# Routed experts in blocks of 128 slots, with each block's up weights copied into one of two fixed tiles

## The diff under test

A block has 128 slots in place of 256, and the fixed number of blocks is 39; the tail is 6 blocks of 128 rows. Only the down weights of the eight experts (1 MB each) stay in SBUF. The up weights of a block (1 MB) are copied by SyncE's queue from DRAM into one of two tiles at fixed addresses, once the up products of the block two before have ended. The up products thus have constant addresses, and the down products still take theirs from a register.

```diff
-RB = 2 * P
+RB = P
 ROUTED = (T * TOPK + E * (RB - 1)) // RB
-TAIL = 3
+TAIL = 6
...
+NUP, NDOWN = 2 * KC * F, 2 * NF * D
...
-def up_products(pe, p_h, w, w0, xT, half):
+def up_products(pe, p_h, w, xT, half):
...
-                last = pe.matmul(p_h[:, f * rows:(f + 1) * rows], w[:, ds(w0 + UP + (wp * KC + k) * F + f * P, P)],
+                last = pe.matmul(p_h[:, f * rows:(f + 1) * rows], w[:, (wp * KC + k) * F + f * P:(wp * KC + k) * F + (f + 1) * P],
...
+def up_load(sp, m, block_expert, b, r):
+
+    e = sp.value_load(block_expert[0:1, ds(b, 1)], min_val=0, max_val=E - 1)
+    sp.dma_start(m.w_up[:, r], m.w_img.rearrange("e p n -> (e p) n")[ds(sp.snap(e * P), P), UP:UP + NUP]
+                 ).then_inc(m.s_wu[r], 16)
...
                 for e in range(E):
-                    sp.dma_start(w_sb[:, e, :], m.w_img[e]).then_inc(s_w[e], 16)
+                    sp.dma_start(w_sb[:, e, :], m.w_img[e, :, DOWN:DOWN + NDOWN]).then_inc(s_w[e], 16)
...
+                sp.wait_ge(s_list, 1)
+                for b in range(2):
+                    up_load(sp, m, block_expert, b, b)
...
-    BESIDE = 4
+    BESIDE = 2
...
-        p_x = m.pb("p_x", [P, 2, 2 * KC * RB], BF16, st)
+        p_x = m.pb("p_x", [P, 2, 2 * CH], BF16, st)[:, :, 0:2 * KC * RB]
...
+                def next_up(b, r):
+                    sp.wait_ge(s_up, 2 * b + 2)
+                    up_load(sp, m, block_expert, b + 2, r)
...
                 with sp.Fori(0, (ROUTED - 3) // 2) as q:
                     for r in range(2):
                         b = 2 * q + 1 + r
+                        next_up(b, 1 - r)
                         sp.wait_ge(s_xt, b + 3)
                         load(b + 4, 1 - r)
                         store(b - 1, r)
...
-                def up(b, r, w0, first=False):
+                def up(b, r, nth, first=False):
                     pe.wait_ge(s_xT, b + 1)
+                    if nth is not shared:
+                        pe.wait_ge(m.s_wu[r], 16 * (nth + 1))
...
                 with pe.Fori(0, PAIRS) as q:
-                    before = weights_of(2 * q + 1)
                     for r in range(2):
                         b = 2 * q + 2 + r
-                        w0 = weights_of(b)
-                        up(b, r, w0)
+                        up(b, r, q + 1)
+                        before = weights_of(b - 1)
                         transposes(b + 2, r, q + 2)
                         down(b - 1, 1 - r, before)
-                        before = w0
...
-                        for tiles in range(tiles, tiles + BESIDE):
-                            combine(tiles)
-                        tiles += 1
+                        if b > ROUTED + 1:
+                            for t in range(tiles, tiles + BESIDE):
+                                combine(t)
+                            tiles += BESIDE
```

More of the change, by code:

```diff
@@ L1074, in down_products @@
                 last = pe.matmul(p_y[:, a, 0:D], hT[:, hp, f * rows + a * P:f * rows + (a + 1) * P],
-                                 w[:, ds(w0 + DOWN + (wp * NF + f) * D, D)],
+                                 w[:, ds(w0 + (wp * NF + f) * D, D)],
                                  start=(f == 0 and n == 0), stop=(f == NF - 1 and n == 2))
     return last
+def up_load(sp, m, block_expert, b, r):
+    e = sp.value_load(block_expert[0:1, ds(b, 1)], min_val=0, max_val=E - 1)
+    sp.dma_start(m.w_up[:, r], m.w_img.rearrange("e p n -> (e p) n")[ds(sp.snap(e * P), P), UP:UP + NUP]
+                 ).then_inc(m.s_wu[r], 16)
 def shared_expert_phase(nc, m, w_sb, s_w, slot_idx, gates, block_expert):
@@ L1119, in shared_expert_phase @@
         s_xs, s_sc = m.sem("shared_rows_out", st), m.sem("rows_scattered", st)
+        s_list = m.sem("blocks_listed", st)
         s_xt, s_xT, s_up = m.sem("x6_transposed", st), m.sem("xT6_ready", st), m.sem("up6_done", st)
@@ L1122, in shared_expert_phase @@
         s_dn, s_add = m.sem("down6_done", st), m.sem("shared_added", st)
-        w, w0 = m.w_shared, 0
+        w = m.w_shared
         with nc.Block() as block:
@@ L1184, in _ @@
                         for half in range(2):
-                            up_products(pe, p_h[:, b % 2], w, w0, xT[:, b % 2], half).then_inc(s_up, 1)
+                            up_products(pe, p_h[:, b % 2], w[:, UP:UP + NUP], xT[:, b % 2], half).then_inc(s_up, 1)
                     if b + 2 < SHARED:
@@ L1194, in _ @@
                             pe.wait_ge(s_hl, 2 * (b - 1) + half + 1)
-                            last = down_products(pe, p_y[:, (b - 1) % 2:(b - 1) % 2 + 1], w, w0, hT[:, (b - 1) % 2], half)
+                            last = down_products(pe, p_y[:, (b - 1) % 2:(b - 1) % 2 + 1], w, DOWN, hT[:, (b - 1) % 2], half)
                         last.then_inc(s_dn, 1)
@@ L1266, in list_blocks @@
                     link(v.tensor_scalar(blk_f[:], blk_f[:], float(E - 1), None, ALU.min))
-                    link(v.tensor_copy(block_expert[:], blk_f[:]))
+                    v.tensor_copy(block_expert[:], blk_f[:]).then_inc(s_list, 1)
                 def copy_xT(b):
@@ L1311, in routed_experts_phase @@
     REST = 2 + 2 * PAIRS
-    BESIDE = 4
-    assert ROUTED % 2 == 1 and TAIL >= 2
+    BESIDE = 2
+    assert ROUTED % 2 == 1 and TAIL >= 2 and (TAIL - 1) * BESIDE <= SHARED
     with ExitStack() as st:
@@ L1317, in routed_experts_phase @@
         h32 = m.sb("h32", [P, NF * RB], F32, st)
-        assert NT * 2 * D == 2 * 2 * NF * RB
-        hT = m.xhl[:].rearrange("p t r d -> p (t r d)").rearrange("p (b r n) -> p b r n", b=2, r=2)
+        assert NT * 2 * D >= 2 * 2 * NF * RB
+        hT = (m.xhl[:].rearrange("p t r d -> p (t r d)")[:, 0:2 * 2 * NF * RB]
+              .rearrange("p (b r n) -> p b r n", b=2, r=2))
         ysb = m.sb("ysb", [P, 2, A, D], F32, st)
@@ L1345, in store @@
                                  ).then_inc(s_yo[r], 16)
+                def next_up(b, r):
+                    sp.wait_ge(s_up, 2 * b + 2)
+                    up_load(sp, m, block_expert, b + 2, r)
                 for b in range(3):
+                    if b == 2:
+                        next_up(0, 0)
                     sp.wait_ge(s_xt, b + 1)
@@ L1360, in _ @@
                     store(b - 1, (b - 1) % 2)
+                for b in range(ROUTED + 5, NB):
+                    sp.wait_ge(s_xt, b - 1)
+                    load(b, b % 2)
                 for t in range(NT):
@@ L1389, in weights_of @@
                 def weights_of(b):
-                    return pe.snap(pe.value_load(block_expert[0:1, ds(b, 1)], min_val=0, max_val=E - 1) * WCOLS)
-                def source(w0):
-                    return (m.w_shared, 0) if w0 is shared else (w, w0)
-                def up(b, r, w0, first=False):
+                    return pe.snap(pe.value_load(block_expert[0:1, ds(b, 1)], min_val=0, max_val=E - 1) * NDOWN)
+                def up(b, r, nth, first=False):
                     pe.wait_ge(s_xT, b + 1)
+                    if nth is not shared:
+                        pe.wait_ge(m.s_wu[r], 16 * (nth + 1))
                     for half in range(2):
@@ L1399, in up @@
                             pe.wait_ge(s_ge, 2 * b + half - 1)
-                        up_products(pe, p_h, *source(w0), xT[:, r], half).then_inc(s_up, 1)
+                        up_products(pe, p_h, m.w_shared[:, UP:UP + NUP] if nth is shared else m.w_up[:, r],
+                                    xT[:, r], half).then_inc(s_up, 1)
                 def down(b, r, w0, first=False):
@@ L1406, in down @@
                         pe.wait_ge(s_hl, 2 * b + half + 1)
-                        last = down_products(pe, p_y, *source(w0), hT[:, r], half)
+                        last = down_products(pe, p_y, *((m.w_shared, DOWN) if w0 is shared else (w, w0)), hT[:, r], half)
                     last.then_inc(s_dn, 1)
@@ L1414, in _ @@
                 transposes(1, 1, 0, first=True)
-                up(0, 0, weights_of(0), first=True)
+                up(0, 0, 0, first=True)
                 transposes(2, 0, 1)
-                up(1, 1, weights_of(1))
+                up(1, 1, 0)
                 transposes(3, 1, 1)
@@ L1420, in _ @@
                 with pe.Fori(0, PAIRS) as q:
-                    before = weights_of(2 * q + 1)
                     for r in range(2):
                         b = 2 * q + 2 + r
-                        w0 = weights_of(b)
-                        up(b, r, w0)
+                        up(b, r, q + 1)
+                        before = weights_of(b - 1)
                         transposes(b + 2, r, q + 2)
                         down(b - 1, 1 - r, before)
-                        before = w0
-                before = weights_of(REST - 1)
                 for b in range(REST, NB):
-                    w0 = weights_of(b) if b < ROUTED else shared
-                    up(b, b % 2, w0)
+                    up(b, b % 2, b // 2 if b < ROUTED else shared)
+                    before = weights_of(b - 1) if b <= ROUTED else shared
```

(7 more changed lines are left out.)

## The program it belongs to

```python
def expert(x, w_up, w_down):                  # 256 -> 1024 -> 256
    return gelu(x @ w_up) @ w_down
shared_out = expert(x, shared_up[0], shared_down[0])
probs = softmax(x @ router_w)                 # 8 routed experts
top_k_prob, top_k_idx = top_k(probs, 2)
for e in range(8):
    routed_out += gates[..., e:e + 1] * expert(x, routed_up[e], routed_down[e])
return shared_out + routed_out + x
```

## Baseline

| | |
|---|---|
| time, median of 3 (lowest to highest) | 1216.06 us (1214.12 to 1218.0) |
| the profiled execution, its time / its span | 1215.73 us / 1214.0 us |
| TensorE (PE) busy | 1110.5 us, 91% |
| VectorE (DVE) busy | 789.8 us, 65% |
| ScalarE (ACT) busy | 504.2 us, 42% |
| GpSimd (POOL) busy | 257.9 us, 21% |
| mean granted TensorE clock | 0.958 of full speed |
| routed stage, first up product to last gather's issue | 904 to 1209 us |

### Its profile

One profiled execution on the slowest core, in us unless ns is written; L12 is line 12 of the kernel. 1 busy time (PEld: TensorE's weight loads), 2 busy tenths in 40 slices (PEclk: granted clock), 3 DMA queues, 4 the chain that ended last, 5 costly groups with the idle time before them and its releaser, 6 DMA issues. The chain is left out here.

```text
span 1214.0 us, 23047 instructions
## 1 busy us (share of the span) xinstructions
PE 1110.5 (91%) x8522; PEld 700.4 (58%) x8542; DVE 789.8 (65%) x1570; ACT 504.2 (42%) x664; POOL 257.9 (21%) x192
## 2 busy tenths in 40 slices
PE   3789999998859999999999999988999999999992
PEld 1557776776522333334333333268988888888981
DVE  5666666665859988888888887037645444444454
ACT  2344554554311466666666666833112111211220
POOL 3200000001400344244052334014640000000046
PEclk9899999999975999999999999987999999999996
DMA  6050000000295708635573420113951111111124
GB/s 202 1 200 1 0 0 0 0 0 27 92 174 115 132 2 278 80 87 186 127 131 106 174 70 2 70 70 142 424 190 53 43 52 43 52 43 52 35 83 143
DMA packets 59519, 111.73 MB, mean 92 GB/s; under 512 B 6014, under 2 KB 47935, under 8 KB 55999
## 3 DMA queue, kind: packets, MB, share of 16 engines
q1 hardware_dynamic: 56382, 102.46, 29.2%
q0 software_dynamic: 3072, 8.39, 2.1%
HBM read 66.40 MB, written 44.43 MB: 91 GB/s over the span
## 5 line engine op out<-in xcount | busy, mean ns | idle before, releaser
L859 DVE TENSOR_REDUCE mx_part<-p_ring 128x1 f32<-128x512 f32 (+4 forms) x640 | 333.8, 576 | 51.4 <-PE p_ring L762 32.6
L817 ACT ACTIVATE pw<-p_st 128x1024 f32<-128x1024 f32 (+4 forms) x296 | 258.1, 919 | 167.5 <-PE p_st L733 166.6
L762 PE MATMUL p_ring<-ks,qs 96*128 96x512 bf16 (+4 forms) x640 | 202.0, 357 | 21.1 <-DMA qs<-q_parts 12.9
L762 PEld LDWEIGHTS p_ring<-ks,qs 96*128 96x128 bf16 x640 | 59.1, 98 | 189.7 <-DVE mx_part L859 138.5
L733 PE MATMUL p_st<-qs,ks 98*128 98x512 bf16 (+4 forms) x592 | 159.2, 356 | 1.8 <-ACT pw L817 1.1
L1447 ACT ACTIVATE h<-p_h 128x1024 f32<-128x1024 f32 x52 | 53.2, 1023 | 231.0 <-PE p_h L1061 231.0
L750 PE MATMUL p_acc<-pw,vg 128*32 128x512 f32 (+4 forms) x1184 | 142.9, 555 | 2.5 <-POOL pw L845 2.0
L1061 PE MATMUL p_h<-xT,w_sb 128*128 128x256 bf16 x1104 | 124.6, 273 | 1.4 <-DVE xT L1459 0.4
L1074 PE MATMUL p_y<-w_sb,xhl 128*128 x1104 | 124.3, 273 | 0.0
L1061 PEld LDWEIGHTS p_h<-xT,w_sb 128*128 x1104 | 107.1, 98 | 16.6 <-issue 4.0
L1074 PEld LDWEIGHTS p_y<-w_sb,xhl 128*128 128x128 bf16 x1104 | 107.0, 98 | 12.0
(11 more groups left out here) (159 smaller groups left out, 1322.9 us busy)
## 6 DMA issues: line engine op xcount, KB each, us to landing
w_img<-w_shared SPq DMA_DIRECT2D x18, 1024.0 KB, 5.1
w_sb<-w_img SPq DMA_DIRECT2D x8, 2048.0 KB, 19.8
xhl<-in_L_ffn_routed_up SPq DMA_DIRECT2D x8, 1024.0 KB, 7.7
xhl<-in_L_ffn_routed_down SPq DMA_DIRECT2D x8, 1024.0 KB, 8.8
xb<-x_slots SPq DMA_DIRECT2D x26, 256.0 KB, 2.7
x_slots<-zeros SPq DMA_DIRECT2D x23, 256.0 KB, 3.3
y_slots<-ysb SPq DMA_DIRECT2D x23, 256.0 KB, 2.2
ks<-k_parts SPq DMA_DIRECT2D x24, 208.0 KB, 7.7
```

The costliest lines, as they stand in the source:

```text
L762: last = pe.matmul(bank[:, 0:w], qs[0:STACK, g % 2, h * T + i * P:h * T + (i + 1) * P], ks[0:STACK, g % 2, h * KT + k0:h * KT + k0 + w], s ...
L817: a.activation(pw[0:keys[j], n % PRING, 2 * pair:2 * pair + 2, off:CH], p_st[0:keys[j], pair, :, off:CH], ACT.Exp, scale=1.0 / 4.0).then_i ...
L859: v.reduce_max(mx_part[:, h * TPC + i % TPC, k0 // CH:k0 // CH + 1], bank[:, 0:w], AX_X).then_inc(s_taken, 1)
```

## On the chip

Faster: a run takes 3.3% less time than it did.

The changed kernel takes 1176.18 us (median of 4 runs, 1173.8 to 1177.75) against 1216.03 us: a ratio of 0.9671, 95% interval 0.9645 to 0.9696, so 3.3% faster. 1174 us was predicted, within 1164 to 1188.

What follows compares the result with a forecast made beforehand. TensorE was taken to set the time: 23 blocks at 11.08 us (254.8 us) become 39 at 5.4 us (210.6 us), 44 us less. 1216 - 44 = 1172, plus 2 us for the first blocks, gives 1174 us, between 1164 and 1188.

Steps and rivals of the forecast that it cites:

- That a block of 128 runs at the pace of the shared blocks: Routed loop: a block's 76 products run like the shared blocks' mixture, 69.4 ns each, 5.28 us.
- The way to be slower: Routed loop: 105 ns per product is the price of issuing with register addresses, not columns; kernel 1272 us; slower given 0.06.
- The block's cost: Routed block of 128 slots: 5.28 us of products plus 0.12 us for loop and register read, 5.4 us; 39 take 210.6 us.
- That the transfers stay hidden: Up weights into the tiles: a 1 MB transfer takes 5.1 us and is needed about 8 us after it may start.
- 2 us for the first blocks: Start of the routed blocks: 2 us added because the first blocks' transfers are less covered.
- That the end does not eat the gain: After the last routed store: the 32 gathers start the whole 44 us earlier; the tail beside them keeps 768 rows.

## Afterwards

### Why the prediction was right, and where its terms were off

The main cause of the outcome: TensorE sets the time of the routed stage, and the fixed number of blocks now covers 4992 slots in place of 5888, at nearly the same cost for a slot (5.59 us for 128 against 11.07 us for 256, 43.7 and 43.2 ns). 23 x 11.07 - 39 x 5.59 = 36.6 us of the 38.1 us by which the span fell. With 47 blocks of 128, 6016 slots, the kernel took 1220.1 us, 0.6% more than the kernel before, and the gain was gone. That the price of a slot stayed is due to the constant addresses of the up weights: with blocks of 128 and register addresses a block takes 8.04 us, 63 ns a slot.

- **That a block of 128 runs at the pace of the shared blocks.** True of the kernel as changed, whose up products have constant addresses like those of the shared blocks. With blocks of 128 slots but the up weights resident and addressed through a register, the kernel took 1267.2 us, 4.6% slower than before. The two halves of the change are nothing, or a loss, alone (the tiles at 256 slots: 0.2% faster), and 3.3% together.
- **The way to be slower**, that the loop's 105 ns a product is the price of issuing with register addresses, was given 1272 us. It is a real mechanism, and the constant up addresses are what kept the kernel from it; the prediction named no reason why it should not come. In the kernel before, the 105 ns were the columns' (48 products over 256 in 5.24 us, their 32 address writes in 4.0 us). That the 1267.2 us of blocks of 128 with register addresses lie close to 1272 is a coincidence: the forecast spread the price over all 76 products, while the trace puts it on the 48 up products (4.22 us, of which their 32 address writes span 4.0, in place of 2.84) and on waits around the reads; the 24 down products of 256 columns keep their register addresses and stay at 2.62 us. With register addresses put back on the tiles, and nothing else, the kernel took 1253.3 us.
- **The block's cost, the step that was mis-sized.** It was put at 5.4 us: 69.4 ns a product, from a window of 20 us in the shared stage, times 76, and 0.12 us for the loop. It was 5.59 us. The window was at fault. It held four up stages of 48 short products and only three whole down stages, so it counted too many of the short ones. The timeline of the kernel before shows the shared block's true period, from one up stage to the next (start us, us, engine, line, what):

```profile
860.19 2.84 PE L1061 MATMUL p_h<-xT,w_shared 128*128 128x128 bf16 x48
862.87 0.39 PE L1161 MATMUL p_x<-identb,xhl 128*128 128x128 bf16 x4
863.10 2.78 PE L1074 MATMUL p_y<-w_shared,hT 128*128 128x256 bf16 x24
865.72 2.84 PE L1061 MATMUL p_h<-xT,w_shared 128*128 128x128 bf16 x48
```

  865.72 - 860.19 = 5.53 us, so the window gave 0.25 us too little a block, while the loop and the transfers added 0.06 us in place of the 0.12. 39 x 0.19 = 7.4 us is what the term missed. Most of that came back uncounted: the tail's first up stage, which the last routed block waits behind, is 2.6 us shorter, the last store and the gathers took 1.8 us less, and the wait for a transfer was 1.2 us shorter than allowed. That the total came within 2 us is in part luck.
- **That the transfers stay hidden.** They did, nearly. They landed in 5.2 us (5.1 us had been read from a transfer of the same size) and had 8.6 us. Cut to 32 KB each, with most of the up weights left out, they gave back 0.05 us a block; the whole kernel then took 1170.9 us, 0.0032 less in its ratio to the kernel before, within the noise of the two intervals. The one wait, in the third block, was forecast as 2 us for the first blocks and was 0.8 us of idle TensorE.
- **That the end does not eat the gain.** It did not: the gathers, forecast to start 44 us earlier, start 37 us earlier and the stretch behind them took 45.7 us in place of 46.8.

The Trainium skill, "TensorE: Matmul & The Clock Gate", section "Back-to-back issue gap", states N / 2.4 + 2.5 ns for isolated products at the full clock, and about 81 ns each for a stream of weight load and product at 128 columns. Here that stream ran at 2.68 us / 48 = 55.8 ns, which is the first formula's value; the 81 ns do not hold for this kernel with constant addresses, and the measurement decides.

The Trainium skill, "DMA: Bandwidth & Descriptors", section "Bandwidth", lists 6.15 us of DMA busy time for 1 MB from DRAM to SBUF issued from GpSimd; no run here shows that. The up transfers, of that size but from SyncE's queue, took 5.2 us from issue to landing.

### What to carry to other kernels

Halving a tile costs nothing only while what has to be issued beside the products still fits under the shorter ones. Here the 32 address writes of an up stage took 4.0 us: they vanished beside 48 products over 256 columns (5.24 us) and set the time beside 128 columns (4.2 us in place of 2.84). The trace of the kernel before shows those 4.0 us already, so such a limit can be read ahead of the change. So when a block is made smaller to waste fewer slots, make its addresses constant with it; a 1 MB copy into a fixed tile, issued two blocks ahead, was nearly free because SBUF had room for it and DMA too (its share rose from 0.15 to 0.69). Read the cost of a block from one start to the next, not from a window's count of products of mixed widths.

### What the runs showed of the hardware that was not expected

- An address taken from a register costs by what it stands beside. The 32 address writes of an up stage came one every 0.13 us, 4.0 us in all, in the kernel before (256 columns) and with blocks of 128 alike. 48 products over 128 columns took 2.84 us with constant addresses and 4.0 to 4.2 us with these writes among them; 24 products over 256 columns took 2.62 us either way, with 16 writes that took 2.0 us.
- A read of one number into TensorE's registers took 0.3 to 0.5 us and showed no wait while the products ahead of it had constant addresses: in the changed kernel it starts 0.9 us before the last of them. With register addresses on the up products it starts behind the last of them, and TensorE waits 0.7 us. Two such reads at the top of a turn of the loop, at 1011.5 and 1012.3 us with the products before them ending at 1012.6, made it wait 0.68 us even with constant addresses; that kernel took 1188.1 us, 11 us more.
- DMA traffic of 233 GB/s beside a full TensorE, in place of 53, went with a block longer by 0.05 us in 5.54, about 1%. Which part of the traffic does it is open.
